# Longer 16-bit clears behind GpSimd's gathers, and a list copy one gather earlier, in a graph network on one core

## The chip, the cores and the metric

The kernel runs on one core of one Trainium2 chip. The metric is device time in microseconds, from three timed runs: median 10066.52, lowest 10065.31, highest 10070.92. A profiled execution stands beside them.

## What is computed

Four graph layers run one after another on 6250 nodes of 128 features, with 100,000 edges that are sorted by destination; each is followed by a residual and a layer norm.

```python
msg = h[src] * norm[:, None]
agg = jax.ops.segment_sum(msg, dst, num_segments=n)
...
aggregated = jax.ops.segment_sum(x[src], dst, num_segments=num_nodes)
...
m = jax.nn.relu(h[src] + edge_attr)
agg = jax.ops.segment_sum(m, dst, num_segments=n)
...
kj = k[src] + e
vj = v[src] + e
alpha = jnp.einsum('ehc,ehc->eh', q[dst], kj) / jnp.sqrt(jnp.asarray(C, x.dtype))
```

The first two lines run twice (two graph convolutions, 128 to 64 to 128 features), the next once (the mean of the neighbours), the next two five times (with an attribute of 128 numbers on each edge), and the last three twice (attention with 4 heads). What matters here is the same in all four: `x[src]`, a gather of one row per edge, and `segment_sum(..., dst)`, the sum of the rows of each destination. The attention layers also gather a key and a value per edge for their scores.

## The kernel before

**Passes.** The aggregation runs eight times, in `_mixed` (line 1799): twice for the first layer's two convolutions (rows of 64 numbers, `rows_hidden`), once for the second layer and five times for the third (rows of 128, `rows_key`). The five of the third layer have an edge attribute to add. In each pass the edges are split in two. The first part, 24 sheaves of 16 tiles of 128 edges, goes through TensorE alone: rows are chosen with one-hot matrices (`leg`, line 2106) and summed (`strike`, line 2128). The rest are "loose" pairs of an edge tile and a node tile, in 149 bunches of three tiles, and these are gathered by GpSimd. Five bunches go ahead of the loop, then twelve to each trip through the loop, six for each sheaf, so that eight passes have 8 x 149 = 1192 bunches.

**GpSimd in a pass.** `fetch` (line 1976 and on) waits until the bunch's list of row numbers lies in `pick`, then issues three indirect DMAs (line 1979), each of which brings 128 rows into one of six buffers (`DRAWS`). Behind the first two of them it clears 32 partitions of 128 32-bit numbers in `idle`, a tile that nothing reads (line 1983). Behind the third comes `index` (line 1973): it waits until TensorE is done with the bunch of six before, and copies the next list, three numbers per partition, from `srcL` to `pick`. The next `fetch` waits for that copy. VectorE adds the edge attribute to a landed bunch (`join`, line 2163), ScalarE applies relu (line 2009) and makes a one-hot matrix (lines 2001 and 2004), TensorE multiplies (`scatter`, line 2071) and VectorE adds the product to the sums (line 2217).

**Score stages.** `_converse` (line 1104) runs twice, once for each attention layer, over 832 pairs in 208 groups of four. GpSimd gathers 1024 bytes per edge, key and value, in four indirect DMAs per group (line 1233). Behind the first, second and fourth it clears 32 x 128 numbers of `idle` (line 1239); behind the third stands `index` (line 1227), the copy of the next group's list, so that one more gather of the old list follows the copy. VectorE multiplies the keys with the queries (line 1431).

**What sets the order.** Every engine has its own block of code, written out by hand, and works through it in order. Waits are counts of semaphores: `_hold(engine, gate, n)` waits until `gate` has reached `n`. GpSimd's order is that of the two loops below. A second stream of DMAs, for one-hot matrices, attributes and spilled values, is issued from SP and is not touched.

```python
for r in range(BUNCH):
    e.indirect_dma_start(gbuf[:, draw(n), r, 0:width], None, table, ...)
    if r < BUNCH - 1:
        e.memset(c.idle[:, r, :], 0.0)
index(i, n + 1)
```

Of the kernel before, what the change touches and what calls it, by code (L numbers as in the profile page):

```python
# [6 lines left out]
BF16 = mybir.dt.bfloat16  # L7
# [6 lines left out]
P = 128  # L14
N, E, D, HID = 6250, 100000, 128, 64
LAYERS, HEADS, HEAD = 5, 4, 32
EDGE_TILES = -(-E // P)
NODE_TILES = -(-N // P)
WINDOWS = NODE_TILES + 1
COLS = WINDOWS * P  # L20
GROUP = 4
# [7 lines left out]
CHUNKS = COLS // CHUNK  # L29
FULL = N // CHUNK  # L30
LOT = 16
SHEAVES = 24
CANDIDATES = E // (LOT * P)
SPAN = 256
MARCH = LOT + NODE_TILES - 1
LEGS = 8
LEG = MARCH // LEGS
HELD = 4
BUNCH = 3
DRAWS = 6  # L40
DEEP = 4
LOOSE = -(-(EDGE_TILES - SHEAVES * LOT + NODE_TILES - 1) // BUNCH)
LBLOCKS = -(-LOOSE * BUNCH // P)
# [3 lines left out]
BODY = 2 * PER  # L47
LEAD = LOOSE - SHEAVES * PER
QUEUE = SHEAVES * LOT
QBLOCKS = QUEUE // P  # L50
assert CANDIDATES - (N - 1) // SPAN >= SHEAVES and SHEAVES % 2 == 0 and QUEUE % P == 0
assert LEAD >= DRAWS - 1 and BODY % DRAWS == 0 and BODY % DEEP == 0 and LCOLS >= (LOOSE + 2) * BUNCH
assert MARCH == LEGS * LEG and LEGS == 8 and LOT == 2 * LEG and HELD == 4
assert (DRAWS + 2 * DEEP) * BUNCH <= 3 * RING * GROUP
# [42 lines left out]
def _setup(ctx, nc):  # L97

    c = Ctx()
    c.nc = nc  # L100

    def sb(name, shape, dt=F32):
        return ctx.enter_context(nc.sbuf_tensor(name, shape, dt))
# [28 lines left out]
    c.relL = c.pairs[:, LCOLS:2 * LCOLS]  # L132
    c.march = c.pairs[:, 2 * LCOLS:2 * LCOLS + SHEAVES * MARCH].bitcast(I32)
    c.tLoose = rows[0:1, 0:LCOLS]
    c.nLoose = rows[0:1, LCOLS:2 * LCOLS]
    c.bases = rows[:, 2 * LCOLS:2 * LCOLS + SHEAVES]
    c.relS = rows[:, 2 * LCOLS + 32:2 * LCOLS + 32 + QUEUE].bitcast(F32)
# [18 lines left out]
    c.product_we = sb("product_we", [P, D])  # L156
    c.We = sb("We", [P, 2, D])
    c.cols = sb("cols", [P, 64])
    c.idle = sb("idle", [32, GROUP, P])

    c.gates = {}

# [76 lines left out]
def _hold(eng, gate, n, tick=None):  # L239

    v = gate.at(n)
    eng.wait_ge(gate.sem, v)
    if tick is not None and not isinstance(v, int):
        eng.sem_inc(tick.sem, 1)


def _loop(eng, first, end):

    return eng.bass.Fori(first, end, engines=[eng.engine], hint_back_edge=True, head_slot={eng.engine: 0})
# [265 lines left out]
def _lots(c, ins, dram, attr, sorted_attr):  # L515
# [3 lines left out]
    ends, shift, number, pair = c.ends, c.shift, c.number, c.pair  # L519
    n, cells = NODE_TILES, NODE_TILES * LOT  # L520
    raw, row = B[0:1, 1024:1024 + 2 * CANDIDATES].bitcast(I32), B[0:1, 1152:1152 + 2 * CANDIDATES]
# [582 lines left out]
def _converse(c, table, query, agg, odd, score, spill, dram, x, skip, offset, spare, weights=()):  # L1104
# [65 lines left out]
    with nc.psum_tensor(c.name("part"), [P, 2, GROUP, 2 * P], F32) as part, \  # L1170
# [50 lines left out]
        @block.gpsimd  # L1221
        def _(e):
            def index(i, g):
                q = i * RING + g
                _hold(e, c.joined, q - RING + 1, c.tick_pool)
                _hold(e, c.spilled[g], 16 * i, c.tick_pool)
                e.tensor_copy(c.idx[:, g, :], c.srcK[:, bass.ds(q * GROUP, GROUP)]).then_inc(c.index.sem, 1)
            index(0, 0)
            with _loop(e, 0, ROUNDS) as i:
                for g in range(RING):  # L1230
                    _hold(e, c.index, i * RING + g + 1, c.tick_pool)
                    for r in range(GROUP):
                        e.indirect_dma_start(gbuf[:, g, r, :], None, table,  # L1233
                                             bass.IndirectOffsetOnAxis(ap=c.idx[:, g, r:r + 1], axis=0)
                                             ).then_inc(c.gathered[g].sem, 16)
                        if r == 2:
                            index(i + (g + 1) // RING, (g + 1) % RING)
                        else:
                            e.memset(c.idle[:, r if r < 2 else 2 + g % 2, :], 0.0)
            e.wait_ge(c.product.sem, c.product.at(GROUPS))  # L1240
            e.memset(odd, 0.0)

# [556 lines left out]
def _mixed(c, kind, table, agg, width, dram, room, begin=None, attr=None, weights=(), fresh=False, fill=None):  # L1799
# [11 lines left out]
    def q_of(i, n):  # L1811
        return i * BODY + (LEAD + n)
# [7 lines left out]
    def draw(n):  # L1820
        return (LEAD + n) % DRAWS
# [49 lines left out]
    with ExitStack() as ctx:  # L1871
# [97 lines left out]
        @block.gpsimd  # L1969
        def _(e):  # L1970
            def index(i, n):
                _hold(e, c.product, q_of(i, n) - DRAWS + 1, c.tick_pool)
                e.tensor_copy(c.pick[:, draw(n), :], c.srcL[:, bass.ds(q_of(i, n) * BUNCH, BUNCH)]  # L1973
                              ).then_inc(c.index.sem, 1)

            def fetch(i, n):
                _hold(e, c.index, q_of(i, n) + 1, c.tick_pool)
                for r in range(BUNCH):
                    e.indirect_dma_start(gbuf[:, draw(n), r, 0:width], None, table,  # L1979
                                         bass.IndirectOffsetOnAxis(ap=c.pick[:, draw(n), r:r + 1], axis=0)  # L1980
                                         ).then_inc(c.drawing[draw(n)].sem, 16)
                    if r < BUNCH - 1:
                        e.memset(c.idle[:, r, :], 0.0)  # L1983
                index(i, n + 1)
            index(0, -LEAD)
            for n in range(-LEAD, 0):
                fetch(0, n)
            with _loop(e, 0, rounds) as i:
                for n in range(BODY):
                    fetch(i, n)  # L1990
            if fill:
                fill.fetch(e)
# [888 lines left out]
def build(nc, ins, out):  # L2881
    with ExitStack() as ctx:
        c = _setup(ctx, nc)
        dram = Ctx()
        dram.t = nc.dram_tensor("walk_edge", [KCOLS], I32, kind="Internal").ap()
# [144 lines left out]
```

## Time and profile before

| what | value |
|---|---|
| median of three timed runs | 10066.52 us |
| profiled execution, its own time | 10071.21 us |
| its span, first to last instruction | 10069.3 us |
| granted TensorE clock, mean over the span | 0.824 |
| busy: TensorE | 7045.0 us (70%) |
| busy: TensorE weight loads | 5970.0 us (59%) |
| busy: VectorE | 5551.5 us (55%) |
| busy: ScalarE | 4595.6 us (46%) |
| busy: GpSimd | 7026.6 us (70%) |
| gathers of the passes (lines 1979), busy | 2661.8 and 883.6 us |
| gathers of the score stages (line 1233), busy | 1629.1 us |
| clears of `idle`, busy | 546.6 and 277.4 us |

Busy time is the union of an engine's instructions over the whole span, in which stages with different limits follow one another; it does not say which engine the others wait for. An indirect DMA counts as busy on GpSimd for the time in which it issues the gather; the transfer itself runs on the DMA engines afterwards. PE is TensorE, PEld its weight loads, DVE VectorE, ACT ScalarE, POOL GpSimd; a q behind an engine's name means its sequencer. "Idle before" is time between the end of the instruction ahead on that engine and the start of this one, with what ended it; "issue" means that nothing the profile shows was waited for.

### The profile page before, as it was taken

Reading aid. Unit: us, or ns where it says so; the run is one execution under the profiler, and the core shown is the slowest. Engines: PE = TensorE matmul, PEld = TensorE weight load, DVE = VectorE, ACT = ScalarE, POOL = GpSimd, SP = SyncE. Lnnn points to the kernel's source line nnn. Section 1 sums busy time; section 2 is a strip of 40 time slices with the busy share of each in tenths; the row PEclk is TensorE's granted clock in tenths of the full one; section 3 lists DMA queues with packets and bytes.
Section 4 is the critical chain, followed back from the end, with each engine's and each line's share of the span. In section 5 each row is a group of like instructions: output and inputs, shape, how many; then the busy total and the mean of one; then the engine's idle time right before and its main releaser. Section 6 shows DMA issues by size and latency. Waiting matters only on the chain. (4 is left out here: it accounts for less than half of the span.)

```text
span 10069.3 us, 261628 instructions
## 1 busy us (share of the span) xinstructions
PE 7045.0 (70%) x61807; PEld 5970.0 (59%) x61808; DVE 5551.5 (55%) x14938; ACT 4595.6 (46%) x11428; POOL 7026.6 (70%) x11106
## 2 busy tenths in 40 slices
PE   4636657767875886887888688688756666556665
PEld 3525545546774775775777677577545555445554
DVE  6835544434445555555555555555636666556667
ACT  0023333324325545454544554545446666356664
POOL 1667767777777774774775677477388886588883
PEclk6568878978997998998899899899867778768787
DMA  1245543334335664664664566466356665356663
GB/s 42 76 116 159 158 127 97 95 86 141 117 111 151 195 192 129 190 192 128 192 195 143 174 195 188 134 193 190 103 149 183 192 182 153 113 166 183 181 194 101
DMA packets 1224482, 1511.26 MB, mean 150 GB/s; under 512 B 206845, under 2 KB 806433, under 8 KB 1207894
## 3 DMA queue, kind: packets, MB, share of 16 engines
q1 hardware_dynamic: 1016374, 1055.75, 33.7%
q0 software_dynamic: 207712, 450.99, 16.9%
q8 instruction: 155, 2.54, 0.1%
q14 instruction: 241, 1.97, 0.1%
HBM read 1276.37 MB, written 229.67 MB: 150 GB/s over the span
## 5 line engine op out<-in xcount | busy, mean ns | idle before, releaser
L1979 POOL DMA_INDIRECT rings<-rows_key,pick x2682 | 2661.8, 992 | 997.2 <-POOL pick L1973 688.0
L2106 PE MATMUL wide<-bigDEF,bigC 128*128 128x128 bf16 (+2 forms) x32256 | 1948.0, 221 | 311.2 <-DVE bigC L2192 142.8
L2001 ACT ACTIVATE rings<-iota,pairs 128x128 f32<-128x128 f32 x3576 | 1170.7, 390 | 2164.7 <-PE part L2071 2110.9
L2106 PEld LDWEIGHTS wide<-bigDEF,bigC 128*128 128x128 bf16 x32256 | 1803.3, 104 | 478.7 <-issue 427.9
L2071 PE MATMUL part<-rings 128*128 128x128 f32 (+1 forms) x7152 | 1187.8, 308 | 970.4 <-DVE bigDEF L2217 394.0
L1233 POOL DMA_INDIRECT bigDEF<-rows_key_value,idx x1664 | 1629.1, 979 | 296.2 <-issue 229.2
L2217 DVE TENSOR_TENSOR bigDEF<-bigDEF,part 128x128 f32 (+1 forms) x3576 | 1014.5, 284 | 1316.3 <-PE part L2071 711.6
L2071 PEld LDWEIGHTS part<-rings 128*128 128x128 f32 (+1 forms) x7152 | 978.5, 198 | 1133.8 <-issue 1045.5
L1979 POOL DMA_INDIRECT rings<-rows_hidden,pick x894 | 883.6, 988 | 334.0 <-POOL pick L1973 229.5
L2128 PE MATMUL lump<-bigDEF,bigC 128*128 128x256 f32 x3840 | 966.7, 397 | 24.4 <-DVE bigDEF L2178 23.7
L1344 PE MATMUL part<-bigB,rings 128*128 x3328 | 698.2, 374 | 355.9 <-DVE bigDEF L1431 203.4
L2163 DVE TENSOR_TENSOR rings<-rings 128x384 f32<-128x384 f32 x745 | 417.5, 560 | 903.9 <-DMA rings<-rows_key,pick 874.1
L1344 PEld LDWEIGHTS part<-bigB,rings 128*128 128x128 f32 x3328 | 607.0, 270 | 447.0 <-issue 446.0
L2128 PEld LDWEIGHTS lump<-bigDEF,bigC 128*128 128x128 f32 x3840 | 721.9, 198 | 114.1 <-DVE bigDEF L2178 24.8
L2178 DVE TENSOR_SCALAR bigDEF<-iota,rows 128x256 f32<-128x256 f32 x2304 | 724.0, 376 | 70.9 <-PE lump L2128 69.2
L2004 ACT ACTIVATE rings<-rings,ones 128x384 f32<-128x384 f32 x1192 | 733.0, 615 | 38.6
L2009 ACT ACTIVATE rings<-rings 128x384 f32<-128x384 f32 x745 | 383.1, 514 | 691.0 <-DVE rings L2163 678.9
L1973 POOL COPY pick<-pairs 128x3 int32 (+1 forms) x1200 | 257.6, 215 | 500.4 <-POOLq L2562 449.1
L1983 POOL MEMSET idle<- 32x128 f32 x2384 | 546.6, 229 | 1.0
L1248 ACT ACTIVATE rings<-iota,pairs 128x128 f32<-128x128 f32 x1680 | 531.2, 390 | 13.4 <-PEq L2496 13.4
L1258 ACT ACTIVATE rings<-turned 128x512 f32<-128x512 f32 x416 | 247.2, 594 | 564.3 <-PE turned L1335 554.1
L1431 DVE TENSOR_TENSOR bigDEF<-bigDEF,part 128x512 f32<-128x512 f32 x416 | 284.5, 684 | 278.0 <-DMA bigDEF<-rows_key_value,idx 277.8
(426 smaller groups left out, 11000.0 us busy)
## 6 DMA issues: line engine op xcount, KB each, us to landing
bigC<-sheaf_hots SPq DMA_DIRECT2D x1152, 256.0 KB
rings<-in_attr SPq DMA_DIRECT2D x2235, 64.0 KB
bigC<-sheaf_attr SPq DMA_DIRECT2D x120, 1024.0 KB
walk_value<-bigDEF SPq DMA_DIRECT2D x416, 256.0 KB
rings<-walk_value SPq DMA_DIRECT2D x416, 256.0 KB
rings<-sheaf_steps SPq DMA_DIRECT2D x192, 256.0 KB
sheaf_hots<-bigC SPq DMA_DIRECT2D x192, 256.0 KB
bigB<-sheaf_hots SPq DMA_DIRECT2D x192, 256.0 KB
```

The lines of the kernel that those rows point to most:

```text
L1233: e.indirect_dma_start(gbuf[:, g, r, :], None, table, bass.IndirectOffsetOnAxis(ap=c.idx[:, g, r:r + 1], axis=0)).then_inc(c.gathered[g].s ...
L1248: e.activation(c.sel[:, g, r, :], c.iota[:, :], ACT.Abs, bias=c.relK[:, bass.ds(q * GROUP + r, 1)], scale=-1.0).then_inc(c.near.sem, 1)
L1344: done = e.matmul(part[:, g % 2, r, 0:D + HEADS], turn[:, g % 2, r, :], query[:, bass.ds(where[r] * (D + HEADS), D + HEADS)], start=True, ...
L1979: e.indirect_dma_start(gbuf[:, draw(n), r, 0:width], None, table, bass.IndirectOffsetOnAxis(ap=c.pick[:, draw(n), r:r + 1], axis=0)).then_ ...
L1983: e.memset(c.idle[:, r, :], 0.0)
L2001: e.activation(to[:, r, :], c.iota[:, :], ACT.Abs, bias=c.relL[:, bass.ds(q * BUNCH + r, 1)], scale=-1.0).then_inc(c.near.sem, 1)
L2004: e.activation(to, to, ACT.Relu, bias=c.ones[:, 0:1], scale=-1.0).then_inc(c.select.sem, 1)
L2071: last = e.matmul(part[0:width, (LEAD + n) % 2, r, :], gbuf[:, draw(n), r, 0:width], sel[:, deep(n), r, :], start=True, stop=True)
L2106: last = e.matmul(to, hot, terms, start=x < LOT and x % batch == 0 and j == 2, stop=x >= MARCH - LOT, skip_group_check=True)
L2128: last = e.matmul(lump[0:width, h, 0:SPAN], room.msg[h][:, a, :], room.marks[:, a % 8, :], start=a == 0, stop=a == LOT - 1)
L2178: e.tensor_scalar(room.marks[:, a % 8, :], c.wide_iota[:, :], c.relS[:, bass.ds(tiles(i, h, a), 1)], None, ALU.is_equal).then_inc(c.marked ...
L2217: e.tensor_tensor(into, into, part[0:width, (LEAD + n) % 2, r, :], ALU.add).then_inc(c.added.sem, 1)
```

## The change

`idle` becomes a tile of 16-bit numbers, two parts of 448 (`REST`) and one of 224 (`SHORT`). Clears that follow each other without a wait between them go to different places, some of them parts of `bigB`, `W1` and `W2` that are free in those stages. In a pass each of the three gathers is now followed by a clear: 448 numbers behind the first and the third, 224 behind the second; and the list copy stands between the second gather and its clear, in front of the third gather. In the score stage the clears stand where they stood, with 448 16-bit numbers for 128 32-bit ones. All clears still cover 32 partitions.

```diff
@@ -29,6 +29,7 @@
 CHUNKS = COLS // CHUNK
 FULL = N // CHUNK
 LOT = 16
+REST, SHORT = 448, 224
 SHEAVES = 24
 CANDIDATES = E // (LOT * P)
 SPAN = 256
@@ -156,7 +157,14 @@
     c.product_we = sb("product_we", [P, D])
     c.We = sb("We", [P, 2, D])
     c.cols = sb("cols", [P, 64])
-    c.idle = sb("idle", [32, GROUP, P])
+    c.idle = sb("idle", [32, 2 * REST + SHORT], BF16)
+
+    spare = c.Bwide[0:32, COLS:WINDOWS * (D + 2 * HEADS)].bitcast(BF16)
+    first, second, short = c.idle[:, 0:REST], c.idle[:, REST:2 * REST], c.idle[:, 2 * REST:]
+    c.rests = [(first, first), (short, spare[:, REST:REST + SHORT]), (second, spare[:, 0:REST])]
+    c.score_rests = [(first, first), (second, second),
+                     None, (c.W1[0:32, :].bitcast(BF16)[:, 0:REST],
+                            c.W2[0:32, :, :].rearrange("p a x -> p (a x)").bitcast(BF16)[:, 0:REST])]
 
     c.gates = {}
 
@@ -1236,7 +1244,7 @@
                         if r == 2:
                             index(i + (g + 1) // RING, (g + 1) % RING)
                         else:
-                            e.memset(c.idle[:, r if r < 2 else 2 + g % 2, :], 0.0)
+                            e.memset(c.score_rests[r][g % 2], 0.0)
             e.wait_ge(c.product.sem, c.product.at(GROUPS))
             e.memset(odd, 0.0)
 
@@ -1979,9 +1987,9 @@
                     e.indirect_dma_start(gbuf[:, draw(n), r, 0:width], None, table,
                                          bass.IndirectOffsetOnAxis(ap=c.pick[:, draw(n), r:r + 1], axis=0)
                                          ).then_inc(c.drawing[draw(n)].sem, 16)
-                    if r < BUNCH - 1:
-                        e.memset(c.idle[:, r, :], 0.0)
-                index(i, n + 1)
+                    if r == 1:
+                        index(i, n + 1)
+                    e.memset(c.rests[r][(LEAD + n) % 2], 0.0)
             index(0, -LEAD)
             for n in range(-LEAD, 0):
                 fetch(0, n)
```

GpSimd's queue in a pass, from the first gather of a bunch to the next bunch's first. `pick` holds the list that a gather reads; "waits index" is the wait for the list copy, "waits product" that for TensorE. Before:

```order
L1979 DMA rings<-rows_key,pick 128x128 [waits index]
L1983 MEMSET idle 32x128
L1979 DMA rings<-rows_key,pick 128x128
L1983 MEMSET idle 32x128
L1979 DMA rings<-rows_key,pick 128x128
L1973 COPY pick<-pairs 128x3 [waits product]
L1979 DMA rings<-rows_key,pick 128x128 [waits index]
```

With the change (`bigB` or `idle` is the place that is cleared):

```order
L1987 DMA rings<-rows_key,pick 128x128 [waits index]
L1992 MEMSET idle 32x448
L1987 DMA rings<-rows_key,pick 128x128
L1981 COPY pick<-pairs 128x3 [waits product]
L1992 MEMSET idle 32x224
L1987 DMA rings<-rows_key,pick 128x128
L1992 MEMSET idle 32x448
L1987 DMA rings<-rows_key,pick 128x128 [waits index]
```

The copy has moved up past the third gather, a short clear stands behind it and a long one behind the third gather; three instructions now lie between the copy and the gather that waits for it, where none lay.

The same queue in the score stage, one group of four gathers. Before:

```order
L1233 DMA bigDEF<-rows_key_value,idx 128x256 [waits index]
L1239 MEMSET idle 32x128
L1233 DMA bigDEF<-rows_key_value,idx 128x256
L1239 MEMSET idle 32x128
L1233 DMA bigDEF<-rows_key_value,idx 128x256
L242 REGISTER_ALU
L1227 ISA [waits joined,spilled2]
L1227 COPY idx<-pairs 128x4
L1233 DMA bigDEF<-rows_key_value,idx 128x256
L1239 MEMSET idle 32x128
```

With the change (`W` is where `W1` and `W2` lie):

```order
L1241 DMA bigDEF<-rows_key_value,idx 128x256 [waits index]
L1247 MEMSET idle 32x448
L1241 DMA bigDEF<-rows_key_value,idx 128x256
L1247 MEMSET idle 32x448
L1241 DMA bigDEF<-rows_key_value,idx 128x256
L250 REGISTER_ALU
L1235 ISA [waits joined,spilled2]
L1235 COPY idx<-pairs 128x4
L1241 DMA bigDEF<-rows_key_value,idx 128x256
L1247 MEMSET W 32x448
```

Nothing has moved here; the three clears are of 448 numbers instead of 128, and gathers and copy stand where they stood.

## Rows read from the trace of the kernel before

**Rows 1.** windows: us; PE, PEld, DVE, ACT, POOL busy (instructions); clock, DMA share, GB/s
```profile
644.00:1380.00 736.00, 490.07 (x5982) 363.31 (x5983) 385.20 (x1286) 242.75 (x610) 540.35 (x895) 0.83 0.56 155
...
3122.00:3834.00 712.00, 575.34 (x6121) 529.92 (x6122) 389.38 (x1072) 364.81 (x855) 544.51 (x895) 0.90 0.64 193
...
7285.00:8430.00 1145.00, 695.97 (x3703) 604.20 (x3702) 657.75 (x1732) 704.80 (x1924) 997.31 (x1663) 0.75 0.62 180
```

**Rows 2.** waits in 600 us of a pass: engine, line, releaser: us, times, longest
```profile
DVE rings L2163 <- DMA rings<-rows_key,pick: 143.7, 69, 5.1
...
POOL rings L1979 <- POOL pick L1973: 99.0, 126, 0.8
...
POOL rings L1979 <- issue: 43.1, 251, 0.9
...
POOL rings L1979 <- PE part L2071: 0.9, 1, 0.9
```

**Rows 3.** timeline of POOL, one bunch of a pass: start, us, instruction [idle before]
```profile
4004.18 0.96 POOL L1979 DMA_INDIRECT rings<-rows_key,pick  x1 [0.78 <-POOL pick L1973]
4005.14 0.23 POOL L1983 MEMSET idle<- 32x128 f32 x1
4005.53 0.95 POOL L1979 DMA_INDIRECT rings<-rows_key,pick  x1 [0.17 <-issue]
4006.48 0.22 POOL L1983 MEMSET idle<- 32x128 f32 x1
4006.87 0.95 POOL L1979 DMA_INDIRECT rings<-rows_key,pick  x1 [0.17 <-issue]
4007.82 0.20 POOL L1973 COPY pick<-pairs 128x3 int32 x1
4008.80 0.96 POOL L1979 DMA_INDIRECT rings<-rows_key,pick  x1 [0.79 <-POOL pick L1973]
```

**Rows 4.** timeline of POOL in the score stage, around a list copy
```profile
8006.88 0.22 POOL L1239 MEMSET idle<- 32x128 f32 x1
8007.27 0.95 POOL L1233 DMA_INDIRECT bigDEF<-rows_key_value,idx  x1 [0.17 <-issue]
8008.23 0.19 POOL L1227 COPY idx<-pairs 128x4 int32 x1
8008.58 0.97 POOL L1233 DMA_INDIRECT bigDEF<-rows_key_value,idx  x1 [0.16 <-POOL idx L1227]
8009.55 0.22 POOL L1239 MEMSET idle<- 32x128 f32 x1
8009.93 0.95 POOL L1233 DMA_INDIRECT bigDEF<-rows_key_value,idx  x1 [0.16 <-issue]
```

**Rows 5.** the passes' gathers, who ended the idle time: us, times
```profile
  POOL pick L1973: 917.5, 1192
```

**Rows 6.** waits in 640 us of the first pass
```profile
ACT rings L2001 <- PE part L2071: 422.4, 106, 8.7
...
POOL pick L1973 <- PE part L2071: 22.0, 20, 2.4
```

**Rows 7.** groups of POOL's instructions, shapes apart: count | busy us, mean ns | idle
```profile
L1979 POOL DMA_INDIRECT rings<-rows_key,pick x2682 | 2661.8, 992 | 997.2 <-POOL pick L1973 688.0 <-issue 303.9 <-PE part L2071 5.3
L1233 POOL DMA_INDIRECT bigDEF<-rows_key_value,idx x1664 | 1629.1, 979 | 296.2 <-issue 229.2 <-POOL idx L1227 66.5 <-DVE bigDEF L1441 0.5
...
L1983 POOL MEMSET idle<- 32x128 f32 x2384 | 546.6, 229 | 1.0
L1239 POOL MEMSET idle<- 32x128 f32 x1248 | 277.4, 222 | 0.8
...
L1241 POOL MEMSET bigB<- 128x6800 f32 x2 | 11.6, 5776 | 1.7 <-PE part L1344 1.7
```

**Rows 8.** timeline of POOL in a pass, a clear that took longer
```profile
4114.11 0.37 POOL L1983 MEMSET idle<- 32x128 f32 x1
4114.65 1.07 POOL L1979 DMA_INDIRECT rings<-rows_key,pick  x1 [0.16 <-issue]
```

## The prediction

> **What bounds the kernel now.** I read the views in this order: the busy times of the stages, who waits for whom inside a pass, GpSimd's own sequence, and the grouped rows that price its instructions. The chain of waits is of no use here: it follows only the last 35 us.
>
> The stages first. In a pass with edges GpSimd is busy 544.51 of 712 us and TensorE 575.34; in a score stage GpSimd is busy 997.31 of 1145 us and no other engine over 705 [rows 1]. Busy shares alone would name TensorE in the passes, so the second view decides: in 600 us of one, VectorE waited 143.7 us for gathered rows to land, while GpSimd waited 0.9 us for TensorE's products, and otherwise 99.0 us for its own list copy and 43.1 us for nothing that the profile shows [rows 2]. The reader should see that GpSimd never waits for the engines that it feeds: its gathers set the pace. The sequence shows of what that pace consists. One bunch, from the first gather of one to the first of the next, takes 4008.80 - 4004.18 = 4.62 us: three gathers of 0.96, 0.95 and 0.95, and 1.76 us between them, made of clears of 0.23 and 0.22 with 0.17 behind each, and of the list copy (0.20) with 0.79 behind it [rows 3]. In the score stage the gaps are 0.22 + 0.17 behind a clear, and only 0.19 + 0.16 around the copy: there the gather behind the copy is the last of the old list, and the first gather of the new list finds its wait long over, with 0.16 in front of it [rows 4].
>
> So time added to GpSimd's sequence is time added to the stage, and time taken out is gained until another engine becomes the limit.
>
> **The change part by part.** Three things change on GpSimd's queue; nothing moves on another engine or on SP, and gathers keep their number and order.
>
> *The list copy moves.* It used to stand behind the third gather, and the next gather waited for it. All 1192 bunches paid that wait, 917.5 us in all, 0.77 each [rows 5]. Now a short clear, the third gather and a long clear lie between copy and next first gather, over 1.5 us even with the shortest clears below. The score stage has this arrangement already, and its first gather comes 0.16 behind the clear [rows 4]; I take 0.165. The copy itself still costs 0.20. Its own wait, for an old product, comes one gather earlier; it was 0.9 us in 600 [rows 2] and 22.0 in the first pass [rows 6], so I add nothing. If that cover were gone, VectorE and TensorE, which wait for gathers, would wait as much longer.
>
> *The clears grow from 128 32-bit numbers to 448 16-bit ones.* What a number costs on GpSimd: a clear of 6800 numbers takes 5776 ns, one of 128 takes 222, so (5776 - 222)/6672 = 0.832 ns a number, with 0.222 - 128 x 0.000832 = 0.115 us that does not depend on length [rows 7]. No row shows a long clear of 16-bit numbers. If time goes by numbers, 448 cost 0.115 + 0.373 = 0.49 us (0.222 before) and 224 cost 0.115 + 0.186 = 0.30. If it goes by bytes, 448 cost as much as 224 of the old kind, 0.30 us, and 224 as much as 112, 0.21. These are my two bounds. I take the first: the rows that I have are of instructions that write one number after another in every partition, and nothing in them shows two being written in one step.
>
> *Does the longer clear lengthen the gap, or does it fill time that the queue needs anyway?* The nearest row is a clear that took 0.37 us instead of 0.22: the next gather still came 0.16 behind its end [rows 8]. So the 0.17 stays behind a clear of any length seen, and I charge the clears in full. Were a clear fully hidden, it would cost nothing; that end is kept for a rival.
>
> *Working.* Between gathers there stood 1.76 us a bunch: two clears and the copy, the 0.17 behind each clear, and the wait of 0.79 [rows 3]. By numbers there will stand 0.49 + 0.165, then copy 0.20 + short clear 0.30 + 0.165, then 0.49 + 0.165: together 1.98, so 0.22 us more a bunch, and gathers evenly about 1.62 apart. The passes have 1192 bunches [rows 5]. In seven of the eight, 1043 bunches, GpSimd sets the pace: 1043 x 0.22 = 229 us. In the first pass ScalarE waited 422.4 us for TensorE and GpSimd already waited for products at times [rows 6], so I count half: 149 x 0.11 = 16 us. In the score stage three clears of a group grow by 0.266 us and nothing is taken out: the 1248 clears [rows 7] make 1248 x 0.266 = 332 us. Sum: 229 + 16 + 332 = 577 us.
>
> What might come back is small: gathers average 0.992 and 0.979 us [rows 7] against 0.95 for an undisturbed one [rows 3, 4], 0.04 x 3576 + 0.03 x 1664 = some 190 us of disturbance in all, and I see no reason why even spacing should remove much of it. I count zero, and up to 150 for the range. In the other direction, 50 us for clears that run into VectorE's accesses as the one of 0.37 us did.
>
> The profiled execution took 10071.2 us, 4.7 above the median of the three timed runs, 10066.5. Against the median the forecast is 10066.5 + 577, rounded to 10640, some 5.7% slower; its own range is 10450 to 10700.
>
> **The rivals.**
>
> *By bytes: faster.* If two 16-bit numbers are written in the time of one, the gaps of a bunch shrink to 0.30 + 0.165 + 0.20 + 0.21 + 0.165 + 0.30 + 0.165 = 1.51, or 0.25 less: 1043 x 0.25 + 149 x 0.125 = 280 us gained in the passes; the score stage loses 1248 x 0.08 = 100. The time is 10067 - 180, about 9890. TensorE would not stop this: at 575 us a pass it could follow bunches of 3.9 us [rows 1]. The deciding point is a price per number: with p in ns the whole change is about -992 + 1894 p us (1120 numbers for each of 1192 bunches, 1344 for each of the score stage's 416 groups), zero at 0.52. For it speaks that bytes written would halve; against it, that no row shows a rate other than 0.832. The Trainium skill bears on both sides, in "VectorE: DVE Perf Modes", section "Zero memsets can be issued as uint32 (trn2)": it says that a memset takes one cycle per element whatever the type, and that zeros in 16 bits may instead be issued as half as many 32-bit ones. By the first statement the sum is my forecast's, by the second, if anything rewrites the clears so, this rival's; both are said of VectorE, and no run here shows either for GpSimd.
>
> *The clear is hidden.* If the sequencer's preparation of the next gather ran beside a long clear, only a few hundredths would stand behind it (0.03 in this sum, as between a gather and the copy behind it [rows 3]): gaps of 0.52 + 0.53 + 0.52 = 1.57, 0.19 less a bunch, 1192 x 0.19 = 226 gained, against 1248 x (0.52 - 0.39) = 162 lost in the score stage: about 10000, and with half of the effect no change that could be told. Against it stands the row with the late clear [rows 8].
>
> *The move does not do what it says.* If the first gather of a list needs 0.62 us beyond a clear wherever the copy stands, 1192 x 0.62 = 739 us come on top: 11380. Against it: in the score stage it does not [rows 4].
>
> **How the numbers follow.** The forecast gets 0.70, by bytes 0.22, hidden 0.05, no effect of the move 0.03. A measurement of this kernel can tell about 0.2%, 20 us, from no change; so slower 0.73, faster 0.24 (by bytes, and 0.02 of hidden), same 0.03. The forecast's own range holds too little for 8 in 10, so the range reaches over the hidden case to the case by bytes: 9860 to 10710; left out are the move without effect and the outer ends.
>
> **What would show it.** In the profile after, the mean of the 448-number clears decides: near 0.49 us I am right, near 0.30 the rival by bytes. The short clear should read 0.30 or 0.21. The first gather of a bunch should stand 0.17 behind a clear with no 0.79 left. A pass with edges should go from 712 us to about 745, a score stage from 1145 to 1145 + 624 x 0.266 = 1311. VectorE should wait longer for gathers in both. I am wrong if the clears read 0.49 and the stages do not grow: then something else than GpSimd's sequence sets the pace.

## The result, and the profile after

The changed kernel is slower: median 10578.92 us of eight runs (10569.60 to 10596.46), against 10068.20 of eight runs of the kernel before (10054.99 to 10074.26); ratio 1.0511, 95% interval 1.0499 to 1.0522. That is 511 us. The forecast was 10640 and 577 us; the direction, the mechanism and the range held, and one term was too large.

The profiled execution of the changed kernel has a span of 10586.3 us, 517 more than before. Lines below `_setup` read 8 or 9 higher than before, and shift by a few in the experiments. First the windows of the first pass, of the first pass with edges and of the first score stage (us; busy time of PE, PEld, DVE, ACT and POOL with instructions; clock, DMA share, GB/s):

```profile
642.00:1392.00 750.00, 495.25 (x6006) 366.95 (x6006) 416.56 (x1292) 242.66 (x609) 657.95 (x1043) 0.84 0.56 153
3189.00:3920.00 731.00, 586.84 (x6114) 541.48 (x6115) 401.42 (x1071) 360.57 (x846) 656.10 (x1043) 0.88 0.61 187
7460.00:8774.00 1314.00, 757.74 (x3703) 666.71 (x3702) 661.25 (x1732) 710.47 (x1924) 1172.39 (x1663) 0.69 0.53 157
```

The pass with edges went from 712 to 731 us and the score stage from 1145 to 1314 [rows 1]. In the score stage GpSimd's busy time grew by 175 us where the stage grew by 169; TensorE's grew by 62 us at a granted clock of 0.69 for 0.75, those of VectorE and ScalarE by under 6.

What waited in 600 us of a pass (engine, line, releaser: us, times, longest):

```profile
DVE rings L2171 <- DMA rings<-rows_key,pick: 147.0, 65, 5.5
...
POOL rings L1987 <- issue: 60.9, 368, 0.2
```

VectorE still waits for gathers, 147.0 us where it was 143.7, and GpSimd's 99.0 us of waiting for its list copy are gone [rows 2]: no row of that kind is left in the stretch. What GpSimd lost there it now spends in clears, as its timeline in a pass shows (start, us, instruction, idle before):

```profile
4120.39 1.07 POOL L1987 DMA_INDIRECT rings<-rows_key,pick  x1 [0.16 <-issue]
4121.46 0.48 POOL L1992 MEMSET idle<- 32x448 bf16 x1
4122.11 1.14 POOL L1987 DMA_INDIRECT rings<-rows_key,pick  x1 [0.17 <-issue]
4123.25 0.20 POOL L1981 COPY pick<-pairs 128x3 int32 x1
4123.38 0.28 POOL L1992 MEMSET bigB<- 32x224 bf16 x1
4123.83 0.98 POOL L1987 DMA_INDIRECT rings<-rows_key,pick  x1 [0.17 <-issue]
4124.81 0.49 POOL L1992 MEMSET bigB<- 32x448 bf16 x1
4125.46 0.95 POOL L1987 DMA_INDIRECT rings<-rows_key,pick  x1 [0.17 <-issue]
```

Every gather stands 0.16 or 0.17 behind a clear, the first of a list too (the one at 4120.39 and the one at 4125.46); before, it stood 0.79 behind the copy [rows 3]. From 4120.39 to 4125.46 this bunch took 5.07 us, with one gather disturbed to 1.14 and one to 1.07. The reader should also look at the copy and the short clear: the copy begins at 4123.25 and takes 0.20, yet the clear begins at 4123.38, before the copy's end. In the score stage:

```profile
8005.76 0.48 POOL L1247 MEMSET idle<- 32x448 bf16 x1
8006.41 0.95 POOL L1241 DMA_INDIRECT bigDEF<-rows_key_value,idx  x1 [0.17 <-issue]
8007.36 0.49 POOL L1247 MEMSET idle<- 32x448 bf16 x1
8008.02 1.31 POOL L1241 DMA_INDIRECT bigDEF<-rows_key_value,idx  x1 [0.17 <-issue]
8009.33 0.19 POOL L1235 COPY idx<-pairs 128x4 int32 x1
```

The clears read 0.48 and 0.49 where they read 0.22 [rows 4], and the gap behind them is still 0.16 to 0.17. The groups of GpSimd's instructions, shapes apart (count | busy us, mean ns | idle before, releaser):

```profile
L1987 POOL DMA_INDIRECT rings<-rows_key,pick x2682 | 2689.8, 1003 | 445.6 <-issue 442.9 <-POOL pick L1981 2.7
L1241 POOL DMA_INDIRECT bigDEF<-rows_key_value,idx x1664 | 1660.1, 998 | 286.6 <-issue 203.0 <-POOL idx L1235 67.5 <-DVE bigDEF L1449 16.0
...
L1992 POOL MEMSET idle<- 32x448 bf16 x1792 | 883.7, 493 | 1.3
L1247 POOL MEMSET idle<- 32x448 bf16 x832 | 408.2, 491 | 0.3
...
L1247 POOL MEMSET W<- 32x448 bf16 x416 | 202.4, 487 | 0.4
L1992 POOL MEMSET idle<- 32x224 bf16 x600 | 169.7, 283 | 0.0
```

448 numbers of 16 bits take 487 to 493 ns and 224, behind the copy, take 283; 128 numbers of 32 bits took 222 and 229 [rows 7]. Gathers got a little longer, 1003 and 998 ns on average for 992 and 979.

Where the 517 us are: from the first gather to the end of the last, the eight passes took 5700.6 us before (735.7, 706.7, 702.8, 710.7, 711.3, 711.1, 711.7 and 710.6) and 5877.8 after (750.1, 735.0, 727.5, 730.3, 734.5, 733.1, 732.8 and 734.5), 177 more; the two score stages took 2288.6 and 2632.3, 344 more. That makes 521; the rest of the program is 4 us shorter than it was.

### The profile page after: what moved, and what is told of

Its sections match the earlier page's. It is cut to its first block and busy times, and to the rows that moved or that the text cites. A ratio compares the mean times of both kernels' runs of the same rounds, so it can differ in the third digit from the quotient of the medians.

```text
span 10586.3 us, 262820 instructions
## 1 busy us (share of the span) xinstructions
PE 7232.9 (68%) x61807; PEld 6151.9 (58%) x61808; DVE 5695.3 (54%) x14938; ACT 4603.6 (43%) x11428; POOL 8310.3 (79%) x12298
## 5 line engine op out<-in xcount | busy, mean ns | idle before, releaser
L1987 POOL DMA_INDIRECT rings<-rows_key,pick x2682 | 2689.8, 1003 | 445.6 <-issue 442.9
L2114 PE MATMUL wide<-bigDEF,bigC 128*128 128x128 bf16 (+2 forms) x32256 | 1975.5, 223 | 271.1 <-DVE bigC L2200 139.3
L2114 PEld LDWEIGHTS wide<-bigDEF,bigC 128*128 128x128 bf16 x32256 | 1829.7, 104 | 438.2 <-issue 384.4
L1241 POOL DMA_INDIRECT bigDEF<-rows_key_value,idx x1664 | 1660.1, 998 | 286.6 <-issue 203.0
L1992 POOL MEMSET idle<- 32x448 bf16 (+1 forms) x2392 | 1053.4, 440 | 1.3
L1352 PE MATMUL part<-bigB,rings 128*128 x3328 | 759.9, 400 | 354.6 <-DVE bigDEF L1439 248.4
L1352 PEld LDWEIGHTS part<-bigB,rings 128*128 128x128 f32 x3328 | 674.5, 296 | 434.9 <-issue 433.3
L2186 DVE TENSOR_SCALAR bigDEF<-iota,rows 128x256 f32<-128x256 f32 x2304 | 817.1, 415 | 68.2 <-PE lump L2136 66.5
```

Source lines behind the costliest of these rows:

```text
L1241: e.indirect_dma_start(gbuf[:, g, r, :], None, table, bass.IndirectOffsetOnAxis(ap=c.idx[:, g, r:r + 1], axis=0)).then_inc(c.gathered[g].s ...
L1352: done = e.matmul(part[:, g % 2, r, 0:D + HEADS], turn[:, g % 2, r, :], query[:, bass.ds(where[r] * (D + HEADS), D + HEADS)], start=True, ...
L1992: e.memset(c.rests[r][(LEAD + n) % 2], 0.0)
L2114: last = e.matmul(to, hot, terms, start=x < LOT and x % batch == 0 and j == 2, stop=x >= MARCH - LOT, skip_group_check=True)
L2186: e.tensor_scalar(room.marks[:, a % 8, :], c.wide_iota[:, :], c.relS[:, bass.ds(tiles(i, h, a), 1)], None, ALU.is_equal).then_inc(c.marked ...
```

## The experiments

Each run was timed beside the kernel before on the same chip, in three groups on three chips. The expectations speak of 10068 us for the kernel before; on these chips it took 10090, 10076 and 10073, so ratios are compared. Where stretches of passes or stages are given, they are read from the timelines, from the first gather to the end of the last, as above. Edits are shown against the changed kernel.

**One part alone.** The passes as changed, the score stages with the old clears (`idle32` is the same place, read as 4 x 128 numbers of 32 bits):

```diff
-                            e.memset(c.score_rests[r][g % 2], 0.0)
+                            e.memset(c.idle32[:, r if r < 2 else 2 + g % 2, :], 0.0)
```

> The passes as in the changed kernel (copy in front of the third gather, clears of 448, 224, 448 numbers of 16 bits), the score stages as before (128 numbers of 32 bits). Theory A, GpSimd's own sequence sets the pace and the parts add up: the eight passes grow by what their gathers' stretches grew in the changed kernel, 177 us in all, so 10068 + 177 = 10245 us, within 20. Theory B, the longer clears cost or give something outside their own stage (buffers come free at other times, the clock): the time differs from 10245 by over 40 us.

Measured: 10265.18 us, ratio 1.0181 (1.0161 to 1.0201); expected were 177 of 10068, 1.0176. This expectation and the next are taken from the changed kernel's own stretches, so these two runs test whether the parts add up, not the forecast.

And the score stages as changed, the passes as before:

```diff
-                    if r == 1:
-                        index(i, n + 1)
-                    e.memset(c.rests[r][(LEAD + n) % 2], 0.0)
+                    if r < BUNCH - 1:
+                        e.memset(c.idle32[:, r, :], 0.0)
+                index(i, n + 1)
```

> The score stages as in the changed kernel (three clears of 448 numbers of 16 bits for each group), the passes as before. Theory A: the two stages grow by 169 and 174 us as in the changed kernel, so 10068 + 343 = 10411 us, within 20. Theory B: it differs by over 40 us, and this and the run with the passes alone don't add up to the 511 us of the whole change.

Measured: 10440.96 us, ratio 1.0350 (1.0333 to 1.0368); expected 1.0341. The two parts add up to 0.0531, and the whole change was 0.0511: within the intervals nothing is seen beside the two stages' own growth. Theory B falls.

**Numbers or bytes.** The same places and bytes as in the changed kernel, cleared as half the numbers of 32 bits:

```diff
-REST, SHORT = 448, 224
+REST, SHORT = 224, 112
...
-    c.idle = sb("idle", [32, 2 * REST + SHORT], BF16)
+    c.idle = sb("idle", [32, 2 * REST + SHORT], F32)
```

(the borrowed places lose their `bitcast(BF16)` likewise).

> The changed kernel with clears of 224 and 112 numbers of 32 bits: the same bytes in the same places, half the numbers. Theory A, by number: a long clear takes 0.30 instead of 0.49 us, the short one 0.19 instead of 0.28; a bunch is 2 x 0.187 + 0.09 = 0.46 us shorter than in the changed kernel, 1043 x 0.46 = 480 us in seven passes and about nothing in the first, the score stages 1248 x 0.187 = 233 us: ratio to before 1.051 - 0.071 = 0.980. Theory by bytes: the ratio stays at 1.051.

Measured: 9857.90 us, ratio 0.9782 (0.9764 to 0.9800), where 0.980 was expected by number and 1.051 by bytes. Its clears:

```profile
L1992 POOL MEMSET idle<- 32x224 f32 x1792 | 553.4, 309 | 1.2
...
L1247 POOL MEMSET idle<- 32x224 f32 x832 | 252.2, 303 | 0.3
...
L1992 POOL MEMSET idle<- 32x112 f32 x600 | 112.9, 188 | 0.0
```

303 to 309 ns for bytes that took 491 to 493 as 16-bit numbers. The changed kernel with the old number of numbers, in 16 bits, says the same from the other side:

```diff
-REST, SHORT = 448, 224
+REST, SHORT = 128, 64
```

> The changed kernel with 128 and 64 numbers of 16 bits for 448 and 224. Theory A, by number: a clear of 128 numbers of 16 bits takes 0.22 us as one of 128 of 32 bits does, the score stages are as long as before; in a pass the gaps of a bunch are 0.22 + 0.165, copy and short clear 0.30 + 0.165, 0.22 + 0.165, together 1.24 against 1.76 before, so 0.52 us less for each of 1192 bunches if GpSimd still sets the pace: 10068 - 620 = about 9450 us. Theory B, another engine becomes the limit as soon as the list copy's wait is gone: the passes gain less than half of that, over 9750 us, and GpSimd is seen waiting for products. Theory C, by bytes, is out if the 128-number clear reads 0.22 and not 0.17 us.

Measured: 9591.97 us, ratio 0.9510 (0.9494 to 0.9525).

```profile
L1992 POOL MEMSET idle<- 32x128 bf16 x1792 | 412.0, 230 | 1.3
...
L1247 POOL MEMSET idle<- 32x128 bf16 x832 | 186.2, 224 | 0.4
...
L1992 POOL MEMSET idle<- 32x64 bf16 x600 | 90.2, 150 | 0.0
```

128 numbers of 16 bits read 224 and 230 ns, as 128 of 32 bits did: theory C is out. Carried over to 10068 us the ratio is 9575, and theory A's 9450 missed by 125 us. Seven passes lost some 520 us together, 0.50 a bunch for 0.52 expected, so theory B is out too; but the first pass went only from 735.7 to 731.4 where the expectation had counted 149 x 0.52 = 77 us, and some 24 us come back outside the gathers' stretches (the passes lost 524 us, the score stages 3, the span 500).

**Four times as many partitions.**

```diff
-    c.idle = sb("idle", [32, 2 * REST + SHORT], BF16)
+    c.idle = sb("idle", [P, 2 * REST + SHORT], BF16)
```

(and the borrowed places over all 128 partitions too).

> The changed kernel with every clear over 128 partitions instead of 32: four times the bytes, the same numbers per partition. Theory A, the price goes by numbers in one partition: clears of 0.49 and 0.28 us, ratio 1.051 within 0.004. Theory B, the amount written or the engine's shared way to the memory counts: longer clears, or VectorE's instructions longer, ratio over 1.06.

Measured: 10644.32 us, ratio 1.0565 (1.0543 to 1.0586): neither theory's number. The clears cost what they cost over 32:

```profile
L1987 POOL DMA_INDIRECT rings<-rows_key,pick x2682 | 2727.4, 1017 | 445.3 <-issue 442.6 <-POOL pick L1981 2.7
...
L1992 POOL MEMSET idle<- 128x448 bf16 x1792 | 885.4, 494 | 1.3
...
L1992 POOL MEMSET idle<- 128x224 bf16 x600 | 170.1, 284 | 0.0
```

494 and 284 ns for four times the bytes, as theory A has it; but the gathers of the passes average 1017 ns for 1003, and 14 ns x 2682 = 38 us are most of the difference of 54. The sign that theory B named is there as well: one of VectorE's instructions is longer. Before, with the change, and here it reads

```profile
L2178 DVE TENSOR_SCALAR bigDEF<-iota,rows 128x256 f32<-128x256 f32 x2304 | 724.0, 376 | 70.9 <-PE lump L2128 69.2
...
L2186 DVE TENSOR_SCALAR bigDEF<-iota,rows 128x256 f32<-128x256 f32 x2304 | 817.1, 415 | 68.2 <-PE lump L2136 66.5
...
L2186 DVE TENSOR_SCALAR bigDEF<-iota,rows 128x256 f32<-128x256 f32 x2304 | 961.0, 477 | 72.1 <-PE lump L2136 70.4
```

that is 376, 415 and 477 ns, while VectorE's sums (line 2217 before) stay at 283 or 284. By the timelines, those of these instructions that overlap a clear of GpSimd take 428, 531 and 606 ns on average, the others 354, 365 and 406; and gathers that run beside one of VectorE's instructions of this line average 1036, 1053 and 1065 ns, the others 978, 985 and 991. So what is written shows beside the clears, not in them: VectorE's instruction is longer beside a clear, and gathers are longer beside that instruction. The clear of 0.37 us and the gather of 1.07 behind it [rows 8] stood beside four of these instructions. No run takes the one away from the other, so it is not shown that this is what lengthens the gathers.

**Does even spacing give anything?** All 1120 numbers of a bunch in one clear behind the first gather:

```diff
-                    e.memset(c.rests[r][(LEAD + n) % 2], 0.0)
+                    if r == 0:
+                        e.memset(c.idle[:, :], 0.0)
```

> The changed kernel, in the passes with all 1120 numbers of a bunch in one clear behind the first gather; the copy still stands in front of the third, the score stages are as in the changed kernel. The gathers of a bunch are then uneven: gaps of 1.05 + 0.165, of 0.365 and of 0.30, together 1.88 as in the changed kernel (1.89 by its medians). Theory A, only the sum of the sequence counts: ratio 1.051, within 0.004. Theory C, even spacing itself gives something (fewer collisions, a steadier clock): over 0.01 above that.

Measured: 10532.64 us, ratio 1.0446 (1.0427 to 1.0465), a little faster than evenly spaced, outside what both theories had.

```profile
4200.52 1.00 POOL L1987 DMA_INDIRECT rings<-rows_key,pick  x1 [0.17 <-issue]
4201.53 0.19 POOL L1981 COPY pick<-pairs 128x3 int32 x1
4201.88 0.97 POOL L1987 DMA_INDIRECT rings<-rows_key,pick  x1 [0.16 <-POOL pick L1981]
4203.15 0.95 POOL L1987 DMA_INDIRECT rings<-rows_key,pick  x1 [0.30 <-issue]
4204.10 1.04 POOL L1993 MEMSET idle<- 32x1120 bf16 x1
```

The gaps are 1.04 + 0.17, then 0.19 + 0.16 around the copy and 0.30: 1.86, for 1.88 expected. What is less beyond that is the length of the gathers, as the groups of its rows show:

```profile
L1987 POOL DMA_INDIRECT rings<-rows_key,pick x2682 | 2656.8, 991 | 560.9 <-issue 400.4 <-POOL pick L1981 138.5 <-PE part L2080 21.9
...
L1993 POOL MEMSET idle<- 32x1120 bf16 x1192 | 1256.3, 1054 | 0.7
```

991 ns on average, for 1003 in the changed kernel: 0.012 x 3 x 1192 = 43 us of the 65. Two profiles of the same passes differ by less than half of that (992 before and 997 in the run of the score stages alone; 1003 and 1005 with the passes as changed). Even spacing gave nothing here; but three clears have become one as well, so why the gathers are shorter is not shown.

**What the clears and the move are worth.** No clear at all, the copy in front of the third gather:

```diff
-                        else:
-                            e.memset(c.score_rests[r][g % 2], 0.0)
...
-                    e.memset(c.rests[r][(LEAD + n) % 2], 0.0)
```

> The changed kernel without any clear behind a gather, in passes and score stages; the list copy stands in front of the third gather. Nothing that is computed depends on the clears. Theory A, each clear costs what it lengthens the gap by: a gather right behind a gather has 0.30 us in front of it (start of the program), so a bunch has gaps of 0.30 + 0.20 + 0.165 + 0.30 = 0.97 against 1.76, 0.79 less, 940 us for 1192 bunches if nothing else limits; a group of the score stage has 0.30 x 3 + 0.36 against 0.39 x 3 + 0.36, 0.27 less, 112 us: 9020 us, or some 300 us more where TensorE, at 3.9 us a bunch, becomes the limit. Theory B, the clears relieve something and gathers without them are disturbed: the mean gather rises from 0.99 to over 1.1 us, and the time is above that of the same kernel with clears of 128 numbers.

Measured: 9208.30 us, ratio 0.9128 (0.9112 to 0.9145), and once more on another chip:

> The kernel without clears and with the list copy in front of the third gather once more, beside the next run on the same chip: ratio 0.913 to before, within 0.003.

Measured: 9188.35 us, ratio 0.9117 (0.9088 to 0.9146). This version and the one with two numbers below are the fastest of all. GpSimd's timeline in a pass, the windows of a pass with edges and of a score stage, and its gathers:

```profile
3199.61 0.95 POOL L1985 DMA_INDIRECT rings<-rows_key,pick  x1 [0.30 <-issue]
3200.87 0.95 POOL L1985 DMA_INDIRECT rings<-rows_key,pick  x1 [0.30 <-issue]
3201.82 0.19 POOL L1979 COPY pick<-pairs 128x3 int32 x1
3202.17 0.97 POOL L1985 DMA_INDIRECT rings<-rows_key,pick  x1 [0.16 <-POOL pick L1979]
3203.45 1.16 POOL L1985 DMA_INDIRECT rings<-rows_key,pick  x1 [0.30 <-PE part L2076]
```

```profile
2878.00:3471.00 593.00, 531.99 (x6007) 491.20 (x6008) 381.92 (x1058) 359.10 (x847) 476.85 (x596) 0.95 0.77 228
6494.00:7604.00 1110.00, 682.60 (x3692) 590.07 (x3693) 654.29 (x1728) 704.53 (x1929) 866.03 (x1040) 0.75 0.65 186
```

```profile
L1985 POOL DMA_INDIRECT rings<-rows_key,pick x2682 | 2636.9, 983 | 692.6 <-issue 518.3 <-POOL pick L1979 141.9 <-PE part L2076 32.4
L1241 POOL DMA_INDIRECT bigDEF<-rows_key_value,idx x1664 | 1643.0, 987 | 470.7 <-issue 400.6 <-POOL idx L1235 66.1 <-DVE bigDEF L1447 4.0
```

A bunch takes 3.84 us here. Gathers without clears take 983 and 987 ns, where they took 992 and 979 before, far from the 1.1 us of theory B, and the time is below that with clears of 128 numbers (0.9510): theory B falls. The pass went from 712 to 593 us, 0.80 a bunch for 0.79 expected. Not all of it arrives: from the first gather of this pass to that of the next, 818.0 us before (3122.6 to 3940.6) became 715.5 (2878.0 to 3593.5), 102.5 less where the gathers' stretch is 117.7 less. TensorE is busy 532 of the 593 us and has more left to do when the last gather is done: from there to the next pass it is busy 90.7 us with 442 matmuls, where it was 77.6 us with 346. The first pass gave 14.5 us where 118 were counted, because there GpSimd now waits for TensorE's products:

```profile
POOL pick L1979 <- PE part L2076: 115.7, 41, 5.9
```

In the whole first pass before, the same wait was 28.7 us (22.0 in the 640 us of [rows 6]). The two score stages gave 75 us together where 112 were expected: the gaps of a group shrank by 0.21 us and not by 0.27, because the first gather and the copy wait longer, and a gather takes 987 ns for 979. In all, the expectation's 9020 was missed by some 170 us; its allowance for TensorE was 300.

And the clears taken out of the kernel before, with the copy where it was, behind the third gather (the score stage's clears go as above):

```diff
-                    if r == 1:
-                        index(i, n + 1)
-                    e.memset(c.rests[r][(LEAD + n) % 2], 0.0)
+                index(i, n + 1)
```

> The kernel before without its clears; the list copy stays behind the third gather. Theory A, a clear costs what it lengthens the gap by: a bunch's gaps are 0.30 + 0.30 + 0.20 + 0.785 = 1.585 against 1.76, 0.175 less, 183 us in seven passes and some 10 in the first; the score stages lose 35 and 40 us as in the run without clears and with the copy moved. Together 270 us: ratio 0.973 to before. The move alone is then worth the rest of that run's 0.913. Theory B, the move is what counts and 128-number clears cost nothing where the copy is waited for: ratio above 0.985.

Measured: 9782.69 us, ratio 0.9707 (0.9690 to 0.9723), for 0.973. The passes gained 0.21 us a bunch for 0.175 expected, because gathers took 978 ns where they took 992.

```profile
L1985 POOL DMA_INDIRECT rings<-rows_key,pick x2682 | 2623.0, 978 | 1250.1 <-POOL pick L1979 687.0 <-issue 543.9 <-PE part L2075 19.1
```

The wait for the copy is as long as before, 687.0 us for 688.0 [rows 7]. So of the 0.087 that the version without clears gains, 0.029 are the clears' and, with the clears gone, 0.058 the move's.

**The smallest clear.** Two numbers instead of none, behind the gathers that the copy does not follow:

```diff
+                    else:
+                        e.memset(c.rests[r][(LEAD + n) % 2][:, 0:2], 0.0)
```

(and in the score stage the same).

> The list copy in front of the third gather, and clears of 2 numbers of 16 bits behind the first and third gather of a bunch and behind the first, second and fourth of a group. Theory A, the line of the clears' price goes on down to nothing: such a clear takes 0.115 us and the gather behind it stands 0.165 off, a gap of 0.28, 0.02 less than the 0.30 of a gather right behind a gather: 2 x 1192 x 0.02 + 1248 x 0.02 = 70 us faster than without clears if GpSimd still sets the pace, ratio 0.906. Rival: any instruction between two gathers costs more than none, the gap is over 0.30 and the ratio above that of the run without clears.

Measured: 9198.04 us, ratio 0.9122 (0.9093 to 0.9151), the same as without: neither theory.

```profile
3199.99 0.97 POOL L1987 DMA_INDIRECT rings<-rows_key,pick  x1 [0.15 <-POOL pick L1981]
3200.95 0.12 POOL L1993 MEMSET bigB<- 32x2 bf16 x1
3201.26 1.02 POOL L1987 DMA_INDIRECT rings<-rows_key,pick  x1 [0.19 <-issue]
3202.28 0.11 POOL L1993 MEMSET idle<- 32x2 bf16 x1
3202.58 0.95 POOL L1987 DMA_INDIRECT rings<-rows_key,pick  x1 [0.19 <-issue]
```

The clear takes 0.11 or 0.12, as the line of prices has it, but the gap behind it is 0.19, not 0.165: the gather comes 0.30 or 0.31 behind the last, as with nothing between them. Below this floor a shorter clear gains nothing.

## Why the prediction was right, and where it was off

**What bounds.** Right, and shown: GpSimd's sequence sets the pace in seven passes and both score stages. In seven passes every run came out within 0.06 us a bunch of the sum of its gaps. Against the kernel before, the change made 0.16 us more a bunch for 0.22 forecast, 128 numbers 0.50 less for 0.52, the clears alone out 0.21 less for 0.175, and no clears with the move 0.80 less for 0.79; against the changed kernel, 32-bit numbers made 0.46 less for 0.46 and one clear 0.05 less for 0.01. The first pass does not follow: the half that the forecast counts there was a guess, and it came out at 14 us for 16, but where the gaps shrank the pass gave 4 us for 77 and 14.5 for 118.

**The price of a clear.** Right: 0.115 us and 0.832 ns a number, whatever its type. 128 (16 bits) read 224 to 230 ns, 224 (32 bits) 303 to 309, 448 (16 bits) 487 to 493, 1120 (16 bits) 1054, for 222, 301, 488 and 1047 by the line. Only the clears right behind the copy read some 20 ns less: 150, 188 and 283 for 64, 112 and 224 numbers, where the line gives 168, 208 and 301. The rival by bytes, 22%, is out. The Trainium skill's sentence in "VectorE: DVE Perf Modes", section "Zero memsets can be issued as uint32 (trn2)", that a memset takes one cycle per element whatever the type, is said of VectorE; these rows agree with it for GpSimd in that the price goes by the number and not by the type, and nothing had rewritten the 16-bit zeros as half as many 32-bit ones.

**The clear in full.** Right: the gap behind clears of 0.22 to 1.04 us is 0.16 to 0.17. The rival of the hidden clear is out; what is hidden is only a clear of next to nothing, whose gap does not fall below 0.30.

**The move.** Right: the wait of 0.79 went to 0.16 or 0.17, and the rival that it would stay is out. Without clears the move alone is worth 0.58 us a bunch in seven passes (4741 us without it, 4132 with it), where the wait's fall from 0.785 to 0.165 makes 0.62.

**The score stages.** Forecast 332 us, measured 344; the clears are as forecast (491 and 487 ns for 488). The gathers are 19 ns longer, which is 32 us; some 20 of these come back in shorter waits in front of the copy and of a list's first gather.

**The passes.** This is the term that was too large: 229 us in seven passes, measured 163 (177 less the first pass's 14). The step that failed is the sum of the gaps, where copy and short clear stood one behind the other as 0.20 + 0.30. In the bunch shown the short clear begins 0.13 behind the copy's start and reads 0.28, together 0.41. Over the 1043 bunches that gap averages 0.60 us where the sum had 0.665, which is 0.07 less. The runs with short clears of 64 and 112 numbers show the same: they begin 0.14 behind the copy's start, and copy and clear together are 0.08 shorter than one behind the other. The rest of the account is small: the gaps before averaged 1.79 a bunch and not the 1.76 of the one bunch read, which takes another 0.03 off, and three gathers that are some 0.01 longer each give 0.03 back. 0.22 - 0.07 - 0.03 + 0.03 = 0.15, against 163/1043 = 0.16 measured. That the instruction behind a copy may begin before the copy's end as the profile shows it stood in no row of before, since no clear followed a copy there.

## What to carry to other kernels

Before filler, moves or spacing on an engine are judged, see whether that engine's own sequence sets the stage's pace: then its instructions are charged nearly in full, and the sum of its gaps forecasts the stage to a few hundredths of a microsecond a round. Instructions that no row has shown next to each other may overlap, as copy and clear did by 0.08 us here. A list that a gather waits for is better copied one gather earlier, so that the wait is over when its turn comes. A gain on the pacing engine can be given back in part behind its last instruction, where the next engine is still at work, and in a stage where that engine already waits for another it hardly arrives.

## What the runs showed of the hardware that was not expected

- A clear of 2 numbers between two gathers is free: 0.11 to 0.12 us in the bunch shown and 0.19 behind it, where two gathers in a row stand 0.30 apart. Below some length, a clear fills time that passes anyway; at 128 numbers it costs 0.08 to 0.09.
- Clears that write four times as much (128 partitions for 32) take the same time (494 ns for 493), but gathers of the passes averaged 1017 ns for 1003, and one of VectorE's instructions 477 ns for 415 (376 before).
- Gathers spaced evenly by long clears took a little longer (1003 ns) than the same ones with one long clear (991), and in the passes those with no clears took least (983 with the move, 978 without). In the score stages they took 979 with clears of 128 numbers, 987 with none and 998 with 448.
